# RMS factors applied after the products, mean squares on ScalarE, residual scales folded into weights, in the third stage of a four-stage kernel

### Which function is being tuned?

```python
def rms_norm(x):
    eps = jnp.asarray(jnp.finfo(x.dtype).eps, x.dtype)
    return x * jax.lax.rsqrt(jnp.mean(jnp.square(x), axis=-1, keepdims=True) + eps)

def mlp(n, fc_w, proj_w):
    h = jax.nn.relu(n @ fc_w)
    return jnp.square(h) @ proj_w
...
n = rms_norm(xm)                      # in front of in_proj, convolution, scan
...
xm = xm + m_mlp_scale[None, None] * mlp(rms_norm(xm), m_fc_w, m_proj_w)
...
n = rms_norm(xa)                      # in front of q_w, k_w, v_w
q = rms_norm(q)                       # per head
k = rms_norm(k)
...
xa = xa + a_mlp_scale[None, None] * mlp(rms_norm(xa), a_fc_w, a_proj_w)
```

### What was edited?

Three norms (in front of both feed-forward parts, and in front of the queries, keys and values) are no longer applied to Z. The transposes read Z itself. The mean squares come from four `Square` activations with a sum on ScalarE, then a multiply-add and a power on GpSimd. Behind a feed-forward part the squared factor (power -1) is applied as the products are added to Z; behind the query, key and value product the factor (power -1/2) is applied as ScalarE evacuates PSUM. The norm in front of the scan (`l3n`) is still applied on VectorE, with its mean squares also from ScalarE. The four scale vectors are multiplied into the weights once, on GpSimd, during the first attention.

```diff
@@ pe_mid, pe_l3_out, pe_relu_mlp
             pe_tok(pe, c, k, wv("l2o"), XT, 0, c.A, "y")
+            pe.wait_ge(GD[LANES], "folded")
...
-            pe.wait_ge(c.D, (k, "normed", 3))
-            pe_tr4(pe, c, k, v["YN"], 0, c.A)
+            pe.wait_ge(c.D, ((g, "am"), "mixed"))
+            pe_tr4(pe, c, k, v["Z"], 0, c.A)
...
         def pe_relu_mlp(pe, c, k, v, fc, pj):
-            yield
-            pe.wait_ge(c.D, (k, "normed", 3))
-            pe_tr4(pe, c, k, v["YN"], 0, c.A)
+            pe.wait_ge(c.D, (k, "z"))
+            pe_tr4(pe, c, k, v["Z"], 0, c.A)
@@ dve_scan
-            tmp = v["yt"][0].rearrange("p (t c) -> p t c", t=2)
-            dve.e.tensor_tensor(tmp, c.ps[0][:, 0:256].rearrange("p (t c) -> p t c", t=2),
-                                wv("msc").unsqueeze(1).to_broadcast([128, 2, 128]), ALU.mult).then_inc(*c.D.inc((k, "out")))
-            dve.wait_ge(c.D)
-            dve.e.tensor_tensor(Z[:, 2 * b:2 * b + 2, :], Z[:, 2 * b:2 * b + 2, :], tmp, ALU.add).then_inc(*c.D.inc())
+            z = Z[:, 2 * b:2 * b + 2, :]
+            dve.e.tensor_tensor(z, z, c.ps[0][:, 0:256].rearrange("p (t c) -> p t c", t=2), ALU.add).then_inc(
+                *c.D.inc((k, "out")))
@@ dve_relu_mlp
-        def dve_relu_mlp(dve, c, k, v, rep):
-            yield from dve_norm(dve, c, k, v["Z"], v["YN"], rms=True, eps=EPS)
+        def dve_relu_mlp(dve, c, k, v):
...
-            scaled(dve, c, k, "sum", "y", v["Z"], rep, v["tmp"])
+            dve.wait_ge(c.G, (k, "rstd"))
+            dve.wait_ge(c.P, (k, "sum"))
+            for t in range(4):
+                z = v["Z"][:, t, :]
+                ins = dve.e.scalar_tensor_tensor(z, c.ps[0][:, 128 * t:128 * t + 128], c.r[:, 40 + t:41 + t], z, ALU.mult,
+                                                 ALU.add)
+            ins.then_inc(*c.D.inc((k, "y")))
+
+        def act_squares(act, c, k, v):
+            for t in range(4):
+                ins = act.e.activation(v["YN"][:, t, :], v["Z"][:, t, :], ACT.Square, accum_out=c.r[:, 32 + t:33 + t])
+            ins.then_inc(*c.A.inc((k, "squares")))
+
+        def pool_mean_square(pool, c, k, power):
+            pool.wait_ge(DD[LANES], "mhalf")
+            pool.wait_ge(c.A, (k, "squares"))
+            pool.e.tensor_scalar(c.r[:, 36:40], c.r[:, 32:36], 1.0 / 128.0, EPS, ALU.mult, ALU.add).then_inc(*c.G.inc())
+            pool.wait_ge(c.G)
+            pool.e.tensor_tensor(c.r[:, 40:44], c.r[:, 36:40], power, ALU.pow).then_inc(*c.G.inc((k, "rstd")))
+
+        def dve_apply(dve, c, k, src, dst):
+            dve.wait_ge(c.G, (k, "rstd"))
+            for i in range(4):
+                dve.e.tensor_scalar(dst[:, i, :], src[:, i, :], c.r[:, 40 + i:41 + i], None, ALU.mult).then_inc(
+                    *c.D.inc((k, "normed", i)))
 
         def act_relu_mlp(act, c, k, v):
-            yield
             act_copy(act, c, k, v["XT"], c.ps[0][:, :], "tr", "xT")
+            act_squares(act, c, k, v)
             yield
@@ dve_mid, dve_l3_out
-            yield from dve_norm(dve, c, k, Z, YN, rms=True, eps=EPS)
+            yield
+            dve_apply(dve, c, k, Z, YN)
...
             mixed(dve, c, (g, "am"), Z, Z, wv("ra0"), XN, wv("ra1"), v["tmp"])
             k = (("l3", g // 4), c.n)
-            yield from dve_norm(dve, c, k, Z, YN, rms=True, eps=EPS)
+            yield
...
-            scaled(dve, c, (("l3", g // 4), c.n), "y_pe", "y", v["Z"], wv("asc"), v["tmp"])
-            yield from dve_relu_mlp(dve, c, (g, "am"), v, wv("amsc"))
+            dve.wait_ge(c.P, (k, "y_pe"))
+            dve.e.tensor_tensor(v["Z"], v["Z"], v4(c.ps[0]), ALU.add).then_inc(*c.D.inc((k, "y")))
@@ act_mid
+            act.wait_ge(c.D, ((g, "l3m"), "mixed"))
+            act_squares(act, c, (g, "l3n"), v)
             act_copy(act, c, (g, "l3m"), XT, c.ps[0][:, :], "tr", "xT")
...
             act_copy(act, c, k, XT, c.ps[0][:, :], "tr", "xT")
-            yield
+            act_squares(act, c, k, v)
+            yield
+            act.wait_ge(c.G, (k, "rstd"))
             for g2 in range(2):
...
-                act.e.copy(QK[:, 2 * g2:2 * g2 + 2, :], p3[:, :, 0:160])
                 for t in range(2):
-                    ins = act.e.copy(heads_of(v, 2 * g2 + t, 1), p3[:, t, 160:192].rearrange(
-                        "p (j d) -> p j d", d=8).unsqueeze(2).to_broadcast([128, 4, 4, 8]))
+                    rs = c.r[:, 40 + 2 * g2 + t:41 + 2 * g2 + t]
+                    act.e.activation(QK[:, 2 * g2 + t, :], p3[:, t, 0:160], ACT.Identity, scale=rs)
+                    ins = act.e.activation(heads_of(v, 2 * g2 + t, 1), p3[:, t, 160:192].rearrange(
+                        "p (j d) -> p j d", d=8).unsqueeze(2).to_broadcast([128, 4, 4, 8]), ACT.Identity, scale=rs)
@@ GpSimd
+        def pool_fold(pool):
+            pool.wait_dma(got_ve)
+            pool.wait_dma(got_wc)
+            pool.wait_dma(got_wm)
+            for w, by in (("mpj", "mmsc"), ("apj", "amsc"), ("ow", "asc"), ("outp", "msc")):
+                x = w3(w)
+                ins = pool.e.tensor_tensor(x, x, wv(by).unsqueeze(1).to_broadcast(list(x.shape)), ALU.mult)
+            ins.then_inc(*GD[LANES].inc("folded"))
```

More of the change, by code:

```diff
@@ L1411, in dve_scan @@
             dve.wait_ge(c.P, (k, "out_pe"))
-            tmp = v["yt"][0].rearrange("p (t c) -> p t c", t=2)
-            dve.e.tensor_tensor(tmp, c.ps[0][:, 0:256].rearrange("p (t c) -> p t c", t=2),
-                                wv("msc").unsqueeze(1).to_broadcast([128, 2, 128]), ALU.mult).then_inc(*c.D.inc((k, "out")))
-            dve.wait_ge(c.D)
-            dve.e.tensor_tensor(Z[:, 2 * b:2 * b + 2, :], Z[:, 2 * b:2 * b + 2, :], tmp, ALU.add).then_inc(*c.D.inc())
+            z = Z[:, 2 * b:2 * b + 2, :]
+            dve.e.tensor_tensor(z, z, c.ps[0][:, 0:256].rearrange("p (t c) -> p t c", t=2), ALU.add).then_inc(
+                *c.D.inc((k, "out")))
+            if b:
+                ended([c.D], ((k[0], "mm"), "z"))
             yield
@@ L1544, in dve_mid @@
                 yield from dve_scan(dve, c, (g, "scan", b), b, v, k)
-            yield from dve_relu_mlp(dve, c, (g, "mm"), v, wv("mmsc"))
+            yield from dve_relu_mlp(dve, c, (g, "mm"), v)
             dve.wait_ge(c.D)
@@ L1593, in dve_l3_out @@
             v = views23(c)
-            scaled(dve, c, (("l3", g // 4), c.n), "y_pe", "y", v["Z"], wv("asc"), v["tmp"])
-            yield from dve_relu_mlp(dve, c, (g, "am"), v, wv("amsc"))
+            k = (("l3", g // 4), c.n)
+            dve.wait_ge(c.P, (k, "y_pe"))
+            dve.e.tensor_tensor(v["Z"], v["Z"], v4(c.ps[0]), ALU.add).then_inc(*c.D.inc((k, "y")))
+            ended([c.D], ((g, "am"), "z"))
+            yield
+            yield from dve_relu_mlp(dve, c, (g, "am"), v)
             yield from dve_post(dve, c, (g, "l3p"), XG[g], v["Z"])
@@ L1688, in pool_mid @@
             yield from pool_norm(pool, c, (g, "l3x"))
-            yield from pool_norm(pool, c, (g, "l3n"))
+            pool_mean_square(pool, c, (g, "l3n"), mhalf)
+            yield
             v = views23(c)
@@ L1695, in pool_mid @@
                 yield from pool_scan(pool, c, (g, "scan", b), b, v, (g, "l3n"))
-            yield from pool_norm(pool, c, (g, "mm"))
+            pool_mean_square(pool, c, (g, "mm"), mone)
             yield from idle(3)
             k = (("l3", g // 4), c.n)
-            yield from pool_norm(pool, c, k)
+            yield
+            pool_mean_square(pool, c, k, mhalf)
             pool_values(pool, c, k, views23(c))
             yield from idle(5)
+        def pool_fold(pool):
[6 more added lines that the diff above has]
+            ins.then_inc(*GD[LANES].inc("folded"))
         def pool_l3_out(pool, c, g):
-            yield from pool_norm(pool, c, (g, "am"))
+            yield
+            pool_mean_square(pool, c, (g, "am"), mone)
             yield from idle(3)
@@ L2471, in pool_program, with attend @@
             sync_all(pool, "p2")
-            phase3(pool, lanes(), pool_l2_in, pool_mid, pool_l3_out, None)
+            def attend(ka, quads, nb, nw):
+                if ka == ("l2", 0):
+                    pool_fold(pool)
+            phase3(pool, lanes(), pool_l2_in, pool_mid, pool_l3_out, attend)
             ended(GD, "p3")
```

### What does the profiler show before the change?

One profiled execution on the slowest core, in us unless ns is written; L12 is line 12 of the kernel. 1 busy time (PEld: TensorE's weight loads), 2 busy tenths in 40 slices (PEclk: granted clock), 3 DMA queues, 4 the chain that ended last, 5 costly groups with the idle time before them and its releaser, 6 DMA issues.

```text
span 3767.2 us, 76091 instructions
## 1 busy us (share of the span) xinstructions
PE 2956.7 (78%) x31950; PEld 2338.8 (62%) x31950; DVE 2391.3 (63%) x6446; ACT 1816.7 (48%) x3876; POOL 516.4 (14%) x643
## 2 busy tenths in 40 slices
PE   5788887778888857878785887977878698686795
PEld 3466665446666647767774665856667487574474
DVE  4655555565555568888887667467575755765427
ACT  3556555555555457777773443324434332343332
POOL 1110001111010132222221101120010211001000
PEclk7889988888998879998897899987989899698797
DMA  2000000000000010000000000000000000001000
GB/s 87 1 1 1 1 1 1 1 1 1 1 1 1 1 51 7 7 7 9 7 1 1 13 2 1 2 1 2 2 1 3 1 1 1 1 3 45 1 1 23
DMA packets 13542, 27.99 MB, mean 7 GB/s; under 512 B 784, under 2 KB 9232, under 8 KB 12688
## 3 DMA queue, kind: packets, MB, share of 16 engines
q1 hardware_dynamic: 13200, 23.12, 1.8%
HBM read 21.02 MB, written 2.10 MB: 6 GB/s over the span
## 4 chain that ended last, share of the span: by engine, by line
PE 50%; DVE 35%; ACT 10%; issue 3%; POOL 1%; DMA 0%; SPq 0%; DVEq 0%; POOLq 0%; ACTq 0%
PE ps L331 6%; DVE LN L1944 5%; PE ps L322 4%; PE ps L1822 3%; PE ps L1303 3%; DVE RS L237 3%; PE ps L388 3%; PE ps L475 3%; PE ps L296 3%; DVE M L491 2%; DVE LN L1957 2%; ACT LN L268 2%; PE ps L1314 2%; DVE LN L258 2%; PE ps L1766 1%
## 5 line engine op out<-in xcount | busy, mean ns | idle before, releaser
L304 ACT COPY LN<-ps 128x512 f32<-128x512 f32 (+4 forms) x592 | 302.9, 547 | 607.4 <-PE ps L296 171.0
L283 POOL TENSOR_TENSOR RS<-RS,MISC 128x4 f32<-128x4 f32 x216 | 219.2, 1015 | 2171.8 <-DVE RS L249 1641.3
L296 PE MATMUL ps<-cons,LN 128*128 128x128 f32 x672 | 141.5, 353 | 346.2 <-DVE LN L256 122.8
L296 PEld LDWEIGHTS ps<-cons,LN 128*128 128x128 f32 x672 | 96.6, 177 | 401.6 <-DVE LN L256 143.1
L491 DVE TENSOR_REDUCE M<-ps 128x6 f32<-128x768 f32 x256 | 242.1, 955 | 139.0 <-PE ps L475 95.6
L1944 DVE TENSOR_TENSOR LN<-LN 128x1024 f32<-128x1024 f32 (+2 forms) x192 | 220.2, 1147 | 27.8 <-ACT LN L304 16.9
L388 PE MATMUL ps<-LN 32*128 32x256 f32 x1024 | 185.3, 436 | 52.9 <-DVE LN L527 32.1
L632 DVE TENSOR_REDUCE M<-ps 128x12 f32<-128x1536 f32 x64 | 112.3, 1755 | 175.0 <-PE ps L378 175.0
L322 PE MATMUL ps<-LN,wAB 128*128 128x512 f32 x384 | 209.2, 678 | 14.2 <-ACT LN L341 8.5
L1822 PE MATMUL ps<-LN,wAB 128*128 128x128 f32 x1024 | 150.9, 310 | 74.2 <-ACT LN L304 73.7
L391 PE MATMUL ps<-LN 32*128 32x256 f32 x1024 | 202.2, 474 | 0.8 <-DVE M L491 0.8
(11 more groups left out here) (345 smaller groups left out, 7493.9 us busy)
## 6 DMA issues: line engine op xcount, KB each, us to landing
wAB<-wb SPq DMA_DIRECT2D x16, 256.0 KB, 2.6
LN<-wd SPq DMA_DIRECT2D x8, 512.0 KB, 6.8
wAB<-wa SPq DMA_DIRECT2D x1, 3840.0 KB, 17.6
wCs<-wc SPq DMA_DIRECT2D x1, 2336.0 KB, 10.6
XA<-xin SPq DMA_DIRECT2D x8, 256.0 KB, 8.5
y<-XA SPq DMA_DIRECT2D x8, 256.0 KB, 2.4
wAB<-wb SPq DMA_DIRECT2D x1, 1024.0 KB, 5.3
wAB<-wm SPq DMA_DIRECT2D x1, 1024.0 KB, 4.8
```

Source lines behind the costliest of these rows:

```text
L283: pool.e.tensor_tensor(c.r[:, 40:44], c.r[:, 36:40], mhalf, ALU.pow).then_inc(*c.G.inc((k, "rstd")))
L296: ins = pe.e.transpose(ps[:, n * 128:(n + 1) * 128], src[:, n, :], ident)
L304: act.e.copy(dst, ps).then_inc(*c.A.inc(named(k, done)))
```

### How fast was the old version?

| | |
|---|---|
| median of three runs | 3773.36 us (3766.54 to 3779.21) |
| the profiled execution, its own time | 3769.0 us |
| its span in the profile | 3767.2 us |
| TensorE busy | 2956.7 us, 78% of the span |
| VectorE busy | 2391.3 us, 63% |
| ScalarE busy | 1816.7 us, 48% |
| GpSimd busy | 516.4 us, 14% |
| chain that ended last | TensorE 50%, VectorE 35%, ScalarE 10%, GpSimd 1% |

### What was expected?

Scans were taken as bound by TensorE, tails by a TensorE-VectorE hand-over. From 3773 us, gains of 26, 12, 4 and 3 make 45 us, less 8 for squares: net 37, so 3736 us, range 3708 to 3764.

### Faster or slower?

The edit saved 2.9% of the run time.

| | before | after |
|---|---|---|
| median | 3771.35 us (4 runs) | 3663.38 us (3662.67 to 3663.81, 4 runs) |
| ratio | | 0.9705, 95% interval 0.9692 to 0.9718 |
| span of the profiled execution | 3767.2 us | 3661.3 us |
| TensorE busy | 2956.7 us | 2927.2 us |
| VectorE busy | 2391.3 us | 2312.6 us |

The change takes 108 us off between the medians, where 37 were predicted. The quotient of the medians is 0.9714, inside the interval of the ratio. VectorE lost 79 us of work in the whole kernel, less than the time fell.

A forecast was written before the change was run, and what follows sets the result against it.

The forecast's parts named there:

- the scans are bound by TensorE: Third stage's scan parts: TensorE busy for all of 132.00 us at full clock, so taking VectorE work away brings nothing.
- the tails are bound by a hand-over between TensorE and VectorE: Tails of the two middle passes: VectorE busy 80.46 of 113.00 us, ScalarE 30.80, clock 0.77.
- both norms go: Tails: eight norms of 2.15 us are 17 us, about three quarters in the chain; 13 us a pass, 26 in two.
- the output parts give 6 us each: Output part: one norm per lane, four times 2.15 us, behind a 1.0 us GpSimd wait; 12 us in two.
- the scales give about 3 us: Scale of the attention output: one pass over 512 elements less per lane, about 3 us gained.
- the start of the middle pass gives 2 us each: VectorE loses 1.16 us of statistics per lane, factor comes through ScalarE and GpSimd; 2 us net per pass, 4 in all.
- the squares on ScalarE cost 8 us net: 32 blocks of four squares, 1.6 us each, ahead of the Relu; 0.5 us for each of about sixteen exposed, 8 us lost.
- The strongest way to the other side: All 32 blocks of squares lie fully in the chain: 51 us cost against 45 gained, 3779 us; slower given 0.07.

### Why was the prediction wrong?

37 us off were predicted and 108 measured. The main cause of the 108 us is the release of TensorE. In the kernel before, each transpose waited for a norm that VectorE applied one step later, behind the Relu products of the other lanes; and as TensorE runs its program in order, the next lane's second feed-forward product stood behind that transpose. With the old statistics and multiplies put back on VectorE but read by nobody, the changed kernel still took 0.9754 of the time before. With nothing added but that the transposes wait for that work, it took 79.5 us more.

A middle pass ends in a tail, the part behind its scan and up to the attention, with two of the three norms of each lane; the third is in the output part behind the attention. Two yardsticks are used below: ratios of times, and the sum of the stretches in the traces that the change shortens (the two middle passes and the two output parts), which is 104.5 us less after the change. Point by point:

- Predicted: the scans are bound by TensorE, and nothing is gained there. This was right. The same scan is 132.0 us before and 131.9 after.
- Predicted: the tails are bound by a hand-over between TensorE and VectorE. This was right. TensorE's idle time before transposes that was ended by a norm's multiplies was 32.8 us in one tail and is 1.3 us now.
- Predicted: both norms go, 2.15 us each, three quarters of them in the chain, so 13 us a tail. This step failed. It took the norm's own instructions out of the chain and left the rest as it was. It did say that the transposes start from Z at once, but gave that no term in the sum. A tail fell by 32.4 us. The cycle from one lane's second product to the next fell from 14.1 to 8.2 us; only 2.15 us of that is one norm's statistics and multiplies (2.5 with its two small operations). Nearly all the rest is two of four Relu products of other lanes and two lanes' transposes, which stood in the chain only for the norm's place. A single-column multiply of 0.13 us in that place, with the transposes waiting for it, gave back 1.1% of the time. The same full work placed right behind Z, with the same wait, was 1.7% faster than one step later. By the stretches of the traces, the wait in the old place with next to no work cost 47 us over the changed kernel, the full work with the wait right behind Z 32, and both together 93: place and length each have a part, and some 14 us come only where both meet.
- Predicted: the output parts give 6 us each. This is the same step. 19.4 and 19.8 us were measured, of which folding the scales alone gave 5.1 and 6.3 on the kernel before, so that some 14 are left for the norm. There VectorE's load played no part: with the old work put back unread the first of them took 66.6 us, against 66.8 in the changed kernel; with the wait 80.3.
- Predicted: the scales give about 3 us. Too small, since only the attention output's was counted, and not the two of the feed-forward parts. Folding all four, each product added in one pass over PSUM, gave 24.6 us between the medians on the kernel before, and 17 in the stretches of the traces. How much of it is left beside the rest of the change was not measured: two of the products are added by four instructions of 344 ns in it, which saves little over the two passes of 0.70 us.
- Predicted: the start of the middle pass gives 2 us each. Measured: about nothing; up to the scan's steady work it is 1.1 us longer in the first half and 1.3 us shorter in the second.
- Predicted: the squares on ScalarE cost 8 us net. What the squares alone cost was not measured. As a choice of engine they pay: with the mean squares taken by statistics on VectorE the kernel was at 0.9785 instead of 0.9705, so with ScalarE it takes 30 us less (23 by the stretches). The price of one block was larger than put, though: a square took 316 ns and the read of its sum another 205, so 2.1 us a block and not 1.6, but ScalarE was busy for 30.8 of 113 us in the tail and had room.
- The strongest way to the other side was that all blocks of squares lie in the chain. It did not happen. Between the second product of one lane and that of the next the chain of the tail has no ScalarE at all.

TensorE's clock gives a part of the gain on top. In the tail the granted clock was 0.77 before and 0.85 after, and the 128 matmuls of the second products took 318 ns on average and then 276. The clock has two levels, 1.2 and 2.4 GHz. Before, it was at the lower one in 2514 to 2520 and 2527.5 to 2533.5 us, among others, around two of the four second products, which took 5.70 and 4.70 us in the chain, against 3.59 for the first. After, it stayed at the higher one up to 2516.5 us, and all four took 3.59 to 3.82. The idle time of TensorE in front of the norms' transposes had fallen from 32.8 to 1.3 us. The clock follows the release: with the wait put back it was 0.78, and the matmuls took 338 ns, against 0.82 and 277 ns with the same work and no wait. The Trainium skill, "TensorE: Matmul & The Clock Gate", Part 1, says that the slow clock is the default state and activity releases it; the traces agree, with 0.77 in the tail, where TensorE stood idle for 48 of 113 us, and 1.00 in the scan, where it was never idle.

The gain can be laid out along one path of kernels, by the stretches of the traces. Folding the scales gives 17 us; the rest of the change, while the transposes still wait for work of the old size, gives nothing (6 us lost); letting them go gives 78; and taking that work off VectorE gives 15 more: 17 - 6 + 78 + 15 = 104. Such a path adds up to the whole by its making. It says how the gain splits when the steps are taken in this order, and is no test of it. By medians and ratios the terms are 25, -7, 80 and 18, together 116 against the 108 measured, and the gap is the spread of these runs. The steps that the change moves along with the rest (one step of the lanes less in front of the first transposes) were not tried alone. They were in place where the wait was put back, and brought nothing there; what they are worth without the wait stays open.

### What carries over to other kernels?

When lanes are interleaved on in-order engines, do not price an operation in the hand-over by its own duration: follow the chain from one lane's product to the next lane's, and count what stands there only because of that operation's place. Look at the idle time that the profile puts down to it on the waiting engine: it was 32.8 us in one tail here, for norms with 17 us of own work, and the tail fell by 32.4. If the operation can't be removed, move it up into the step that makes its input: that alone was worth 61 to 65 of some 80 us here.

### What did the runs show of the hardware?

An activation with a sum is two instructions in the trace. This is the changed kernel's ScalarE in the tail, 2465 to 2545 us:

```profile
L1478 ACT ACTIVATE LN<-LN 128x128 f32<-128x128 f32 x32 | 9.7, 329 | 0.0
...
L1478 ACT ACTIVATION_READ_ACCUMULATOR LN<-LN 128x1 f32 x32 | 7.0, 218 | 0.0
```

The read of the 128x1 sum costs two thirds of the square of 128x128 in front of it.

What no semaphore binds together ran side by side: VectorE carried its old work, 76.4 us busy in a tail of 87.9, at a cost of 7 us in that tail, while one semaphore at the wrong place cost 24 us in the same stretch, as the middle pass took 317.9 us without the wait and 342.0 with it. The Trainium skill, "Trainium Architecture — The Big Picture", Inside one NeuronCore, says that the engines run in parallel and synchronize only through semaphores, and the traces agree, with these 7 and 24 us.
